# Attention in a fused kernel of 32 batches: probabilities turned by VectorE, masks by quarter and by pair, values through DRAM

## The edit

VectorE turns the probabilities from `pr` to `pt` by 32x32 blocks, and TensorE's `turn_probs` goes. The mask on keys now picks even or odd 32-row quarters (`odd`), that on probabilities stays with even or odd rows (`pair`); the order of the blocks in scores and attend follows. ScalarE masks the probabilities from SBUF, behind `take_turned` of the step before. GpSimd makes the probabilities ahead of `x3`, and writes them in plain order. The values go to a DRAM buffer in one transfer and come back to the diagonal in four; keys still take four. The core of the diff:

```diff
                 after(sp, s_done, b - 2)
-                for q in range(NQ):
-                    sp.dma_start(bk[32 * q:32 * q + 32, slot, q, :], ct[32 * q:32 * q + 32, :]).then_inc(bk_in[slot], 16)
...
-            def values_to_rows(b, slot):
+                for q in range(2):
+                    for a in range(2):
+                        part = slice(64 * q + a, 64 * q + 64, 2)
+                        sp.dma_start(bk[part, slot, 2 * q + a, :], ct[part, :]).then_inc(bk_in[slot], 16)
...
+            def values_out(b, slot):
                 after(sp, vt_ready, b)
...
                     sp.wait_ge(bv_in[slot], quarters_count(b - 2, slot))
-                for a in range(2):
-                    for n in range(2):
-                        sp.dma_start(vx[n:P:2, slot, a * D:(a + 1) * D], vt[a:P:2, slot, n * D:(n + 1) * D]).then_inc(vx_in[slot], 16)
+                sp.dma_start(v_dram[slot], vt[:, slot, :]).then_inc(v_out[slot], 16)
             def values_to_diagonal(b, slot):
-                sp.wait_ge(vx_in[slot], quarters_count(b, slot))
+                sp.wait_ge(v_out[slot], pair_count(b, slot))
                 after(sp, av_done, b - 2)
-                for q in range(NQ):
-                    sp.dma_start(bv[32 * q:32 * q + 32, slot, q, :], vx[32 * q:32 * q + 32, slot, :]).then_inc(bv_in[slot], 16)
+                by_quadrant = v_dram[slot].rearrange("(q r) (c f) -> c r q f", q=NQ, c=NC)
+                for c in range(NC):
+                    sp.dma_start(bv[32 * c:32 * c + 32, slot, c, :].rearrange("r (q f) -> r q f", q=NQ), by_quadrant[c]).then_inc(bv_in[slot], 16)
...
             keys_to_diagonal(0, 0)
-            values_to_rows(0, 0)
+            values_out(0, 0)
             for b in range(1, B):
...
                 values_to_diagonal(b - 1, (b - 1) % 2)
-                values_to_rows(b, b % 2)
+                values_out(b, b % 2)
             values_to_diagonal(B - 1, (B - 1) % 2)
...
                 after(pe, sd_ready, b - 1)
-                out = ps_s.rearrange("p (m q r j) -> p m r q j", q=NQ, r=2, j=H)
-                for m in range(NC):
-                    for r in range(2):
-                        for c in range(NC):
-                            g = r * 16 + c * NC + m
-                            mm = pe.matmul(out[32 * c:32 * c + 32, m, r], km[:, 2 * H * g:2 * H * (g + 1)],
-                                           bk[:, slot, :, H * g:H * g + H], start=True, stop=True, skip_group_check=True)
+                for m in range(NG // NC):
+                    for c in range(NC):
+                        g = c * (NG // NC) + m
+                        mm = pe.matmul(ps_s[32 * c:32 * c + 32, m * NQ * H:(m + 1) * NQ * H], km[:, 2 * H * g:2 * H * (g + 1)],
+                                       bk[:, slot, :, H * g:H * g + H], start=True, stop=True, skip_group_check=True)
                 mm.then_inc(s_done, 1)
...
-            def turn_probs(b):
-                after(pe, pr_ready, b)
-                if b == 0 or b >= B - 3:
-                    after(pe, y1_ready, min(b + 3, B - 1))
-                else:
-                    after(pe, ot_ready, b - 1)
-                for n in range(W // P):
-                    mm = pe.transpose(turned_probs(b)[:, n * P:(n + 1) * P], pr[:, n * P:(n + 1) * P], idn[:, :])
-                mm.then_inc(p_done, 1)
...
                 after(pe, dec_turned, min(b, 1))
-                for m in range(NC):
-                    for a in range(2):
-                        for c in range(NC):
-                            g = m * 8 + c * 2 + a
-                            v = a * 16 + c * NC + m
-                            at = (m * 2 + a) * NQ * DH
-                            mm = pe.matmul(ps_a[32 * c:32 * c + 32, at:at + NQ * DH], am[:, 2 * H * g:2 * H * (g + 1)],
-                                           bv[:, slot, :, DH * v:DH * v + DH], start=True, stop=True, skip_group_check=True)
+                for m in range(NG // NQ):
+                    for q in range(NQ):
+                        g, v = m * NQ + q, q * (NG // NQ) + m
+                        mm = pe.matmul(ps_a[32 * q:32 * q + 32, m * NC * DH:(m + 1) * NC * DH], am[:, 2 * H * g:2 * H * (g + 1)],
+                                       bv[:, slot, :, DH * v:DH * v + DH], start=True, stop=True, skip_group_check=True)
                 mm.then_inc(av_done, 1)
...
                 after(pe, on_ready, b)
-                after(pe, am_ready, b)
+                after(pe, ot_ready, b - 1)
                 for c in range(C):
-                    tokens = ps_t[:, c * S:(c + 1) * S].rearrange("p (t r m) -> p r m t", t=G, r=2)
-                    for r in range(2):
-                        mm = pe.transpose(tokens[:, r], on[:, r * D + c * P:r * D + (c + 1) * P], idn[:, :])
+                    for a in range(2):
+                        mm = pe.transpose(ps_t[:, c * S + a * P:c * S + (a + 1) * P], on[:, a * D + c * P:a * D + (c + 1) * P], idn[:, :])
                 mm.then_inc(t_done, 1)
...
                     variances(ps_t, 2, x2[:, 1, :])
-                if has(i + 1):
-                    turn_probs(i + 1)
...
                     l1(i + 4)
-                if has(i + 1):
-                    turn_probs(i + 1)
                 if i == 0:
...
-            def pair_keys(b):
+            def mask_keys(b):
                 if isinstance(b, int) and b == 0:
...
                 for x in range(2):
-                    ins = act.activation(km[:, :].rearrange("p (u x h) -> p x u h", x=2, h=H)[:, x], ct[:, :].rearrange("p (u h) -> p u h", h=H), ACT.Copy, scale=pair[:, x:x + 1])
+                    ins = act.activation(km[:, :].rearrange("p (u x h) -> p x u h", x=2, h=H)[:, x], ct[:, :].rearrange("p (u h) -> p u h", h=H), ACT.Copy, scale=odd[:, x:x + 1])
                 ins.then_inc(km_ready, 1)
...
-            def take_probs(b):
-                after(act, p_done, b)
+            def mask_probs(b):
+                after(act, pt_ready, b)
                 after(act, av_done, b - 1)
                 for x in range(2):
-                    ins = act.activation(am[:, :].rearrange("p (u x h) -> p x u h", x=2, h=H)[:, x], turned_probs(b).rearrange("p (u h) -> p u h", h=H), ACT.Copy, scale=pair[:, x:x + 1])
+                    ins = act.activation(am[:, :].rearrange("p (u x h) -> p x u h", x=2, h=H)[:, x], pt[:, :].rearrange("p (u h) -> p u h", h=H), ACT.Copy, scale=pair[:, x:x + 1])
                 ins.then_inc(am_ready, 1)
...
                     exp(i + 1)
-                    pair_keys(i + 2)
+                    mask_keys(i + 2)
                 y(i + 4)
                 if i == -3:
-                    pair_keys(0)
+                    mask_keys(0)
                 if i == -3:
...
                     root(1, SU_VARO)
+                    mask_probs(0)
                 if i >= -2:
...
                     put_parameters(i + 4)
-                if has(i):
-                    take_probs(i)
                 if has(i + 4):
...
                     r(i - 2, j % 2)
+                if has(i + 4):
+                    make_w1(i + 4)
                 if has(i + 1):
...
                     z(i - 1, (j + 1) % 2)
-                if has(i + 4):
-                    make_w1(i + 4)
                 if has(i + 2):
-                    pair_keys(i + 2)
+                    mask_keys(i + 2)
                 if isinstance(i, int) and i == 0:
...
                     take_turned(i)
+                if has(i + 1):
+                    mask_probs(i + 1)
                 if has(i - 2):
...
                 after(pool, ex_ready, b)
-                after(pool, p_done, b - 1)
-                pool.tensor_tensor(pr.rearrange("p (v j r) -> p v r j", r=2, j=H), ex.rearrange("p (v r j) -> p v r j", r=2, j=H),
-                                   sinv[:, :].rearrange("p (v r) -> p v r", r=2).unsqueeze(3).to_broadcast([P, NG // 2, 2, H]),
-                                   ALU.mult).then_inc(pr_ready, 1)
+                after(pool, pt_ready, b - 1)
+                pool.tensor_tensor(pr.rearrange("p (u j) -> p u j", j=H), ex.rearrange("p (u j) -> p u j", j=H),
+                                   sinv[:, :].unsqueeze(2).to_broadcast([P, NG, H]), ALU.mult).then_inc(pr_ready, 1)
...
                     scale_down(i + 5, (j + 1) % 2)
+                if has(i + 1):
+                    probs(i + 1)
                 if has(i - 1):
                     make_x3(i - 1, (j - 1) % UNROLL, (j + 1) % 2)
-                if has(i + 1):
-                    probs(i + 1)
                 if has(i + 5):
...
                 setup(dve.tensor_reduce(pair[:, :], idn[:, :].rearrange("p (m x) -> p x m", x=2), AX.X, ALU.max))
+                setup(dve.tensor_reduce(odd2[:, :, :], idn[:, :].rearrange("p (q x e) -> p x q e", q=2, x=2), AX.X, ALU.max))
+                setup(dve.tensor_reduce(odd[:, :], odd2[:, :, :], AX.X, ALU.max))
                 assert count[0] == SU_PAIR
...
+            def turn_probs(b):
```

(25 more changed lines are left out.)

## The program it belongs to

```python
x = x + L0(x, cond)                       # down 256->64, relu, up 64->256, residual
x = x + L1(x, cond)                       # 256->256, clipped
kx = modulated_linear(x, s, ...).reshape(B, N, H, D)       # N = 256 tokens, H = D = 16
q = k = v = kx
scores = jnp.einsum('bnhd,bnjd->bnhj', q, k) / math.sqrt(D)
A = jax.nn.softmax(scores, axis=-1)
out = jnp.einsum('bnhj,bnjd->bnhd', A, v).reshape(B, N, F)
x = x + modulated_linear(out, s, ...)
x = x + L3(x, cond)                       # 256->30->256
```

## The kernel as it stood

| | before |
|---|---|
| device time, median of 3 | 395.87 us (392.73 to 402.78) |
| the profiled execution: its own time / span | 395.97 us / 394.2 us |
| TensorE matmul busy | 372.9 us (95%) |
| ScalarE busy | 282.1 us (72%) |
| VectorE busy | 261.0 us (66%) |
| GpSimd busy | 258.2 us (65%) |
| chain of waits, share of TensorE | 78%; its line L430 (the probabilities' transposes) 3% |
| scores / attend matmuls (L419 / L445) | 2048 each, mean 220 ns each, 35.4 us busy for attend |
| VectorE transpose of 128x512 (L980) | mean 1054 ns |
| ScalarE mask, half of the tile, from SBUF (L585) / from PSUM (L652, 100 to 320 us) | mean 713 ns / 683 ns |
| GpSimd 128x512: x3 (L786) / probabilities (L778) | mean 1091 ns / 1050 ns |

### Profiler output for the unedited kernel

One profiled execution on the slowest core, in us unless ns is written; L12 is line 12 of the kernel. 1 busy time (PEld: TensorE's weight loads), 2 busy tenths in 40 slices (PEclk: granted clock), 3 DMA queues, 4 the chain that ended last, 5 costly groups with the idle time before them and its releaser, 6 DMA issues.

```text
span 394.2 us, 14975 instructions
## 1 busy us (share of the span) xinstructions
PE 372.9 (95%) x5714; PEld 283.8 (72%) x5714; DVE 261.0 (66%) x388; ACT 282.1 (72%) x599; POOL 258.2 (65%) x290
## 2 busy tenths in 40 slices
PE   3999698999999999999999999999999999999885
PEld 3566465787787778777778778777877777777662
DVE  0565968666776777676766677677767676667411
ACT  2635574877788777887777778877778877777641
POOL 5653577777777778887776777777888776723311
PEclk9999899999999999999999999999999999999988
DMA  6649543455555545555555555455555555333311
GB/s 228 231 146 314 176 118 115 129 176 169 176 181 162 169 152 151 169 164 174 184 173 165 174 179 175 162 160 162 154 167 158 181 168 170 107 97 111 105 47 53
DMA packets 37977, 62.61 MB, mean 159 GB/s; under 512 B 8316, under 2 KB 17018, under 8 KB 37658
## 3 DMA queue, kind: packets, MB, share of 16 engines
q1 hardware_dynamic: 24810, 28.86, 25.4%
q10 hardware_dynamic: 13104, 32.85, 25.2%
HBM read 28.02 MB, written 8.50 MB: 93 GB/s over the span
## 4 chain that ended last, share of the span: by engine, by line
PE 78%; issue 9%; DVE 5%; DMA 3%; POOL 2%; ACT 1%; SPq 1%; ACTq 0%; DVEq 0%; POOLq 0%
PE ps_k L465 14%; PE ps_k L405 13%; PE ps L393 12%; PE ps_f L377 7%; PE ps_g L419 7%; PE ps_g L445 7%; PE ps_h L361 4%; PE ps_h L356 4%; PE ps_g L430 3%; PE ps_g L455 3%; DMA bk<-ct 2%; DMA cols<-columns 1%; POOL su L778 1%; PE ps_g L382 1%; POOL x L786 1%
## 5 line engine op out<-in xcount | busy, mean ns | idle before, releaser
L793 POOL TENSOR_TENSOR wk<-w3s,bc 128x512 f32<-128x512 f32 x28 | 36.1, 1288 | 66.2 <-ACT pa L594 66.2
L465 PE MATMUL ps_k<-su,wo 128*128 128x256 f32 x256 | 65.6, 399 | 1.1 <-ACT wo L631 1.1
L405 PE MATMUL ps_k<-wk,x 128*128 128x256 f32 x256 | 63.8, 392 | 2.7 <-ACT su L670 1.4
L644 ACT ACTIVATE y<-ps,cols,pa 128x256 f32<-128x256 f32 x64 | 32.7, 560 | 39.5 <-PE ps L393 39.4
L393 PE MATMUL ps<-x,w 128*128 128x256 f32 x256 | 60.7, 380 | 0.0
L405 PEld LDWEIGHTS ps_k<-wk,x 128*128 128x128 f32 x256 | 46.0, 189 | 18.1 <-issue 13.2
L465 PEld LDWEIGHTS ps_k<-su,wo 128*128 128x128 f32 x256 | 47.0, 193 | 9.7 <-ACT wo L631 1.3
L786 POOL TENSOR_TENSOR x<-x,su 128x512 f32<-128x512 f32 x32 | 34.9, 1091 | 28.3 <-ACT su L670 28.3
L766 POOL TENSOR_TENSOR x<-x,yc 128x512 f32<-128x512 f32 x32 | 41.2, 1286 | 16.4 <-DVE yc L966 16.4
L393 PEld LDWEIGHTS ps<-x,w 128*128 128x128 f32 x256 | 46.4, 190 | 6.0 <-issue 0.8
L992 DVE TENSOR_REDUCE smax<-ps_g 128x32 f32<-128x512 f32 x32 | 22.1, 691 | 33.6 <-PE ps_g L419 33.5
(11 more groups left out here) (112 smaller groups left out, 758.9 us busy)
## 6 DMA issues: line engine op xcount, KB each, us to landing
bc<-rows_dram ACTq DMA_DIRECT2D x28, 448.0 KB, 5.0
bk<-ct SPq DMA_DIRECT2D x128, 64.0 KB
vx<-vt SPq DMA_DIRECT2D x128, 64.0 KB, 1.9
bv<-vx SPq DMA_DIRECT2D x128, 64.0 KB
outT<-su ACTq DMA_DIRECT2D x32, 256.0 KB, 2.1
xin<-xT ACTq DMA_DIRECT2D x28, 256.0 KB, 2.8
su<-wdec ACTq DMA_DIRECT2D x1, 1935.0 KB, 8.4
su<-wdec ACTq DMA_DIRECT2D x1, 1920.0 KB, 9.8
```

Source lines behind the costliest of these rows:

```text
L405: mm = pe.matmul(ps_k[:, a * D:(a + 1) * D], x2[:, slot, c * S + a * P:c * S + (a + 1) * P], wk[:, par, c, :], start=(c == 0), stop=(c == ...
L465: mm = pe.matmul(ps_o[:, o * S:(o + 1) * S], wo[:, par, c, o * P:(o + 1) * P], ot[:, c * S:(c + 1) * S], start=(c == 0), stop=(c == C - 1) ...
L793: pool.tensor_tensor(wk[:, par, :, :], wks[:, :, :], bc[:, par, R_DK:R_DK + D].unsqueeze(1).to_broadcast([P, C, D]), ALU.mult).then_inc(wk ...
```

## Forecast, written ahead of the run

The prediction took TensorE's own instructions to bound the kernel where the change acts. From 395.9 us it took 15 for the removed transposes and added 1 for the ends: about 382 us, range 375 to 391 us.

## Timing with the edit

Change in run time: -2.9%.

The changed kernel takes 383.11 us (median of 4 runs, 381.14 to 385.55), the kernel before 395.38 us in the same setting: a ratio of 0.9711, 95% interval 0.9663 to 0.976, so 2.9% faster. Two later sets of the same kernel gave 0.976 (0.9681 to 0.9839) and 0.9714 (0.9675 to 0.9753).

What follows compares the result with a forecast made beforehand.

Steps and rivals of the forecast that it cites:

- TensorE bounds the step: From 200 to 320 us TensorE is busy 119.34 of 120.00 us, so one batch's step lasts its instructions, 11.46 us.
- a ring of 11.8 us: Strongest way to slower: y waiting for the mask stretches the loop to 11.8 us, kernel about 406 us; slower by over 2% 0.08.
- The transposes cost about 0.45 us a step, 0.53 at most: TensorE's four transposes of the probabilities before the next step's first matmul: removal saves about 0.45 us, at most 0.53.
- Over 32 batches that is 14 to 17 us: Whole kernel: TensorE's saving from the removed transposes, counted for all 32 batches, was put at 14 to 17 us.
- The ends lose about 1 us: At the kernel's ends, outside the steady steps, the change was expected to cost about 1 us.
- VectorE's turn has room: One more 128x512 VectorE transpose a batch, 1.05 us, before the keys' addition where 0.65 us are idle; projection has about 3 us spare.
- The values' way through DRAM is free: The values' transfers through DRAM were claimed to have over a step of slack.
- The ring that the mask closes: Loop from y through parameters, GpSimd, turn and mask back to y, since y waits for the mask: about 9.7 us.

## Looking back

### Why the prediction was right in its mechanism, and where its terms were off

The main cause is shown. The kernel runs as long as TensorE's own instructions, and the change takes four transposes a batch off TensorE: the regular step falls from 10.59 to 10.15 us. With four idle transposes put back into the changed kernel it took 398.97 us and the step was 10.59 us again; with the transposes left out of the kernel before, and neither VectorE's turn nor the new orders nor the way through DRAM put in, it took 384.72 us, beside 383.11 us for the whole change and 395.38 us for the kernel before.

Point by point:

- *TensorE bounds the step.* Right: 99.20 of 100.00 us busy after the change too. But the prediction read one step of 11.46 us as the step. The regular one was 10.59 us; that step held a pause of 0.66 us within attend. The bound it set for a slowdown, a ring of 11.8 us, was thereby about 0.9 us too high.
- *The transposes cost about 0.45 us a step, 0.53 at most.* Measured 0.44.
- *"Over 32 batches that is 14 to 17 us."* This is the term that was mis-sized. 25 regular steps at 0.44 us give 11.0 us, and 9.0 to 10.5 us of that was left in three profiles. The tail behind them gave 1.9 us more at equal clock. In the first steps TensorE waits for others anyway, and taking work off it gave no sure gain: they ended between 1.8 us sooner and 3.7 us later. A saving per step must be multiplied by the steps that the engine bounds.
- *The ends lose about 1 us.* No such loss is seen in the tail. It was 2.0 to 3.6 us shorter in three profiles, and 1.9 us in each without the stretches at half clock: eight matmuls of the last projection took 3.65 us in the profile before and 1.97 us in those after, and one profile after lost 1.6 us in the same way. The loss that was put down made up for part of the saving that was too large, so it is partly luck that 382 us fell so near to 383.11 us.
- *VectorE's turn has room.* Right: 0.73 us where 1.05 was put down, and the kernel without it, with only TensorE's transposes left out, had the same regular step of 10.15 us. The Trainium skill, "VectorE: DVE Perf Modes", section "The three transpose paths", says that VectorE transposes 32x32 blocks only, never a whole 128x128 tile. The trace agrees with the use made of it: the 32-row quadrants need no more, and one instruction of 0.73 us on VectorE, 66% busy before, replaced 0.44 us on TensorE, 95% busy before.
- *The values' way through DRAM is free.* Right: in the changed kernel TensorE shows no wait for the values' transfers, while over the old eight transfers they came 2.5 us late once, near the end, in the kernel with only the transposes left out.
- *The ring that the mask closes (y, parameters, GpSimd, turn, mask, y) stays below the step.* Right in most steps, but little slack is left for a disturbance. y, ScalarE's activation in the second layer, used to wait 1.14 us for TensorE; now it starts behind the mask. x2, the input of the keys' matmuls, was ready 1.3 us ahead of them in most steps before, and 0.6 to 0.9 us in most steps now. When ScalarE's issue of one transfer takes 1.4 to 1.9 us instead of 0.34, x2 is late and the keys wait: two to six times, 1.6 to 3.2 us in all. The prediction counted nothing for this. Moving the mask did not win it back. Behind y the step became 10.30 us (382.64 us in all). Behind the parameters' copy the PSUM of the keys came free late instead, since ScalarE reached z, its reading of the output projection, only behind the mask and w1, the scaling of the second layer's weights; the kernel took 391.66 us beside 383.24 us. So the mask's place ahead of y is no part of the gain's origin, yet with w1 where the change puts it the gain depends on it.

What makes those issues long was not tried and stays open. They go with the shorter step: 5, 5 and 6 of 28 issues in the changed kernel's profiles took 1.1 to 1.9 us, and 7 of 28 took 1.3 to 2.3 us in each of two others with a step near 10.15 us, one of them without VectorE's turn, the new orders and the way through DRAM. In the profiles with a step of 10.59 us (the kernel before, and the transposes put back) and of 10.30 us (the mask behind y) none took more than 0.51 us.

### What to carry to other kernels

When one engine is full in the steady part, price a change by the spacing of the instructions it takes off that engine, times the steps in which it is full, and count start and tail apart. Take the regular step from many steps, not from one. Then look at what an engine with room had as slack: work put into it may be free on average and still let a stall upstream become a wait of the bounding engine.

### What the runs showed of the hardware that was not expected

- VectorE's transposes of one 128x512 f32 tile in SBUF differ: 0.73 us for the probabilities, which are written in plain order, and 1.02 to 1.07 us for values and keys, whose output is strided. That the order is the reason was not tried by itself.
- One and the same issue on ScalarE's queue, a broadcast load of 448 KB, takes 0.34 us in most steps and 1.1 to 2.3 us in some, but only in the profiles with a step near 10.15 us.
- The granted clock at the start differs between executions of one kernel: 0.50 from 24 to 28 us, the 1.2 GHz level, in one, and 1.00 from 25 to 30 us in another, after TensorE had been busy without a break from 15 to 20 us in both. The step it fell in took 9.57 us instead of 6.27. The Trainium skill, "TensorE: Matmul & The Clock Gate", section "Part 1: The HAM clock gate", says that the number of slow matmuls at a kernel's start varies from run to run of the same kernel. These two profiles agree that it varies, though here the slow stretch comes after five microseconds at clock 1.00 (15 to 20 us).
